# Seven pairs of row tiles instead of six go through Strassen's products, with loads and operations around them reordered

**Profile.** One profiled execution on the slowest core, in us unless ns is written; L12 is line 12 of the kernel. 1 busy time (PEld: TensorE's weight loads), 2 busy tenths in 40 slices (PEclk: granted clock), 3 DMA queues, 4 the chain that ended last, 5 costly groups with the idle time before them and its releaser, 6 DMA issues.

```text
span 223.6 us, 3196 instructions
## 1 busy us (share of the span) xinstructions
PE 216.2 (97%) x1164; PEld 185.8 (83%) x1164; DVE 166.5 (74%) x224; ACT 65.9 (29%) x100; POOL 124.2 (56%) x91
## 2 busy tenths in 40 slices
PE   8899998999999999999999999999999999999993
PEld 7699997898888988898778888888888888888882
DVE  7177999997659528985479599958986588569574
ACT  2434573552011016144236222222222222222100
POOL 1049335300000000508894999989997997997424
PEclk9699999999999999999999999999999999999999
DMA  5996999920000000010202101994485247126703
GB/s 174 359 271 209 390 346 386 367 95 0 0 0 1 3 0 0 0 36 14 94 3 91 49 0 47 310 292 153 142 269 203 78 150 272 63 63 226 248 29 141
DMA packets 17182, 31.15 MB, mean 139 GB/s; under 512 B 4176, under 2 KB 4432, under 8 KB 17168
## 3 DMA queue, kind: packets, MB, share of 16 engines
q1 hardware_dynamic: 15552, 27.28, 36.1%
q10 hardware_dynamic: 1616, 3.69, 4.8%
HBM read 22.57 MB, written 8.39 MB: 138 GB/s over the span
## 4 chain that ended last, share of the span: by engine, by line
PE 84%; DMA 4%; DVE 3%; POOL 3%; SPq 3%; issue 2%; ACT 0%; DVEq 0%
PE bank L1104 51%; PE bank L1089 20%; PE bank L1020 7%; PE ps_score_t L1039 4%; DMA mix_w<-cond_w_dram 4%; POOL one_hot_assign L497 2%; SPq L291 1%; DVE bias_rows L728 1%; POOL y_lo L440 1%; PE ps_score L1050 1%; SPq L274 1%; PE ps_score L1104 1%; DVE y_all L736 1%; DVE mix_w L715 1%; ACT y_hi L581 0%
## 5 line engine op out<-in xcount | busy, mean ns | idle before, releaser
L440 POOL TENSOR_TENSOR y_lo<-y_all,y_hi 128x1024 fp32r<-128x1024 f32 x7 | 17.1, 2441 | 76.1 <-ACT y_hi L581 76.1
L464 POOL TENSOR_TENSOR y_lo<-y_all,y_hi 128x512 fp32r<-128x512 f32 x32 | 46.1, 1445 | 10.5 <-ACT y_hi L678 10.2
L678 ACT ACTIVATE y_hi<-y_all 128x512 fp32r<-128x512 f32 x32 | 20.2, 632 | 63.3 <-PE bank L1104 59.8
L1104 PE MATMUL bank<-t_hi,y_hi 128*128 128x512 f32 x96 | 37.5, 390 | 0.0
L1104 PE MATMUL bank<-t_lo,y_hi 128*128 128x512 f32 x96 | 37.3, 389 | 0.0
L1104 PE MATMUL bank<-t_hi,y_lo 128*128 128x512 f32 x96 | 37.3, 389 | 0.0
L1020 PE MATMUL bank<-mix_w,y_all 128*128 128x128 f32 x256 | 32.9, 286 | 2.0 <-DMA mix_w<-cond_w_dram 1.2
L1020 PEld LDWEIGHTS bank<-mix_w,y_all 128*128 128x128 f32 x256 | 31.5, 200 | 2.9 <-DMA mix_w<-cond_w_dram 1.5
L581 ACT ACTIVATE y_hi<-y_all 128x1024 fp32r<-128x1024 f32 x16 | 17.0, 1060 | 40.1 <-DVE y_all L736 22.0
L1104 PE MATMUL bank<-B_hi,y_hi 128*128 128x512 f32 (+1 forms) x72 | 27.8, 387 | 0.0
L1104 PE MATMUL bank<-B_lo,y_hi 128*128 128x512 f32 (+1 forms) x72 | 27.6, 383 | 0.0
(11 more groups left out here) (112 smaller groups left out, 380.1 us busy)
## 6 DMA issues: line engine op xcount, KB each, us to landing
out_dram<-y_all SPq DMA_DIRECT2D x25, 256.0 KB, 2.8
y_all<-x_dram SPq DMA_DIRECT2D x11, 512.0 KB, 8.9
y_all<-x_dram SPq DMA_DIRECT2D x18, 256.0 KB, 3.3
b_raw<-ffn_w_dram SPq DMA_DIRECT2D x4, 1024.0 KB, 7.5
y_all<-x_dram ACTq DMA_DIRECT2D x4, 512.0 KB, 4.9
more<-x_dram SPq DMA_DIRECT2D x7, 256.0 KB, 3.2
x_parked<-x_dram SPq DMA_DIRECT2D x4, 256.0 KB, 4.6
mix_w<-x_dram SPq DMA_DIRECT2D x3, 256.0 KB, 3.2
```

The source lines that it names most:

```text
L440: eng.tensor_tensor(y_lo[i // 2 % 2][:, k, :, :], y_all[:, i, :, :], y_hi[i // 2 % 2][:, k, :, :].bitcast(F32), ALU.subtract).then_inc(sig ...
L464: pool.tensor_tensor(lo, left_source(product), hi.bitcast(F32), ALU.subtract).then_inc(left_lo, 1)
L678: act.activation(left_parts(product)[0], left_source(product), ACT.Copy).then_inc(left_hi, 1)
L1104: mm = pe.matmul(bank[:, columns], a[:, c, :], b[:, c, columns], start=(c == 0 and m == 0), stop=(c == HC - 1 and m == 2))
```

**Old kernel.**

| | before |
|---|---|
| median of 3 runs (lowest, highest) | 225.24 us (224.94, 225.33) |
| the profiled execution's own time | 225.35 us |
| its span | 223.6 us |
| TensorE matmul busy | 216.2 us (97%) |
| VectorE busy | 166.5 us (74%) |
| GpSimd busy | 124.2 us (56%) |
| ScalarE busy | 65.9 us (29%) |
| chain that ended last, TensorE's share | 84% |
| DMA moved | 31.15 MB, mean 139 GB/s |

**Task.**

```python
w = weights[subjects]                       # (32, 64, 64), gathered
b = biases[subjects]
y = einsum('bct,bcd->bdt', x, w) + transpose(b, (0, 2, 1))
rows = y.reshape(-1, 1024)                  # 2048 rows
dots = softmax(rows @ centroids.T / 0.1)    # 64 clusters
hits = dots > 0.01
query_sel = any(hits, axis=1)
row_sel = any(hits, axis=0)[assignments]
dense = rows @ weight.T + bias              # 2048 x 1024 x 1024
out = x + where(query_sel[:, None] & row_sel[None, :], dense, 0)
```

**Change tried.**

- Pair 4 (tiles 8 and 9) moves from the plain products to Strassen's; one pair is left plain. Its parked blocks, their masks and additions go.
- Without the plain products of pair 4, the mixing of tiles 12 to 15, the differences and splits of weights, the scores and the first products stand closer together, in a new order on TensorE, VectorE, ScalarE and GpSimd. The matmuls that count the hits and spread the mask stand two products later.
- The load of the assignments moves from behind five tile loads to ahead of tile 1, with the centroids; GpSimd makes its one-hot form before its first split.
- The two gathers of tile 0's matrices are issued by two engines, each after one register load.
- The weight blocks are loaded behind the tiles 5, 6, 9 and 10 in place of 4, 6, 8 and 9.
- The 9 warm-up matmuls are of 512 columns in fp32r in place of 128 columns in fp32, with one more after the last bias matmul.

```diff
@@ -16,6 +16,7 @@
 P = 128
 BANK = 512
 WARM_UP = 9
+WARM_BETWEEN = (0, 0, 0, 1)
 
 THRESHOLD = 0.01
 TEMPERATURE = 0.1
@@ -32,11 +33,11 @@
 
 
 
-PLAIN = [3, 4]
-PAIR_ORDER = [6, 7, 0, 1, 2, 5]
+PLAIN = [3]
+PAIR_ORDER = [6, 7, 0, 1, 2, 4, 5]
 PRODUCTS = [("P1", 6), ("P2", 6), ("P1", 7), ("P2", 7), ("P5", 6), ("P5", 7), ("P6", 6), ("P6", 7), ("P1", 0), ("P2", 0)]
 PRODUCTS += [(p, s) for p in ("P7", "P4", "P3") for s in (6, 7)]
-for _s, _t in ((0, 1), (1, 2), (2, 5)):
+for _s, _t in ((0, 1), (1, 2), (2, 4), (4, 5)):
     PRODUCTS += [("P5", _s), ("P1", _t), ("P6", _s), ("P2", _t), ("P7", _s), ("P4", _s), ("P3", _s)]
 PRODUCTS += [(p, 5) for p in ("P5", "P6", "P7", "P4", "P3")]
...
@@ -56,7 +57,7 @@
 SPLIT_AT = {product: n for n, product in enumerate(SPLITS)}
 
 
-PARTS_FREE = {10: 3, 11: 4, 12: 7, 13: 8}
...
@@ -73,14 +74,13 @@
 FINISHED += [("C12", 5)]
 
 FREED_AFTER = {"P1": "E1", "P2": "C11", "P6": "EV", "P5": "X", "P7": "C22", "P4": "C21", "P3": "C12"}
-PARKED_LATE = {0: [("D21", 3), ("D22", 3)], 1: [("D11", 4), ("D12", 4)], 2: [("D21", 4), ("D22", 4)]}
+PARKED_LATE = {0: [("D21", 3), ("D22", 3)]}
 
 PLAIN_FINISHED = [(b, s) for s in PLAIN for b in ("D11", "D12", "D21", "D22")]
 
 X_BY_ACT = 5
 BLOCKS = ("C11", "C22", "C21", "C12")
-
-PLAIN_PRODUCTS = [(b, PLAIN[0]) for b in ("D11", "D21", "D12", "D22")] + [(b, PLAIN[1]) for b in ("D12", "D22", "D11", "D21")]
+PLAIN_PRODUCTS = [(b, PLAIN[0]) for b in ("D11", "D21", "D12", "D22")]
 TURN_OF = {}
 for _b in BLOCKS:
     for _s in [s for b, s in FINISHED if b == _b] + [5] * (_b in ("C22", "C21")):
...
-                    subj_i[0:1, first * PER:(first + tiles) * PER], engines=[mybir.EngineType.SP], min_val=0, max_val=S - 1,
-                    skip_runtime_bounds_check_because="subjects are indices of the table")
+                values = subjects_at_places(mybir.EngineType.SP, first * PER, tiles * PER)
                 return {first + n: values[n * PER:(n + 1) * PER] for n in range(tiles)}
...
+                    gather(sp, i, h, subject)
 
             sp.dma_start(subj_i[:, :], subjects[0, :].partition_broadcast(K)).then_inc(subj_loaded, 16)
             sp.dma_start(x_tile(0)[:, 0:T // 2], x_rows[0:P, 0:T // 2]).then_inc(first_x_loaded, 16)
             sp.wait_ge(subj_loaded, 16)
-            subjects_at = subjects_of(0, 2)
-            load_mix_w(0, subjects_at[0])
-            load_mix_w(1, subjects_at[1])
+
+            gather(sp, 0, 0, subjects_at_places(mybir.EngineType.SP, 0, 1)[0])
+            load_mix_w(1, subjects_of(1, 1)[1])
             for i in range(2, TILES):
...
                 load_mix_w(i, subjects_at[i])
-                if i == 4:
+                if i == 5:
                     load_w(sp, "B11")
                 if i == 6:
                     sp.wait_ge(assign_ready, 1)
                     load_w(sp, "B21")
-                if i == 8:
+                if i == 9:
                     load_w(sp, "B12")
-                if i == 9:
+                if i == 10:
                     sp.wait_ge(bias_spread, 4)
...
@@ -403,22 +410,19 @@
             store("C21", 7)
             store("C12", 6)
             store("C12", 7)
-            for s, t in ((0, 1), (1, 2), (2, 5)):
+            for s, t in ((0, 1), (1, 2), (2, 4), (4, 5)):
                 load_c22(s)
                 if t != 5:
-                    load_c11(2 if t == 1 else 5)
+                    load_c11(PAIR_ORDER[PAIR_ORDER.index(t) + 1])
                 store("C11", t)
                 load_c21(s)
                 load_c12(s)
-                first, second = PARKED_LATE[s]
-                store_parked(*first)
-                if t != 5:
-                    load_parked(*PARKED_LATE[t][0])
+                if s == 0:
+                    store_parked("D21", 3)
                 store("C22", s)
                 store("C21", s)
-                store_parked(*second)
-                if t != 5:
-                    load_parked(*PARKED_LATE[t][1])
+                if s == 0:
+                    store_parked("D22", 3)
                 store("C12", s)
             load_c12(5)
             load_c22(5)
...
@@ -492,15 +496,14 @@
                 a12 = y_half(2 * s, 1)
                 pool.tensor_tensor(a12, a12, y_half(2 * s, 0), ALU.subtract).then_inc(s_made["S4"], 1)
 
-            lower(pool, 0, y_lo_even)
             pool.wait_ge(assign_loaded, 16)
             pool.tensor_scalar(one_hot_assign[:, :], assign_i[:, :], number[:, 0:1], None, ALU.is_equal).then_inc(assign_ready, 1)
+            lower(pool, 0, y_lo_even)
             for i in range(2, 8, 2):
                 lower(pool, i, y_lo_even)
             split_w(pool, "B21", 1)
             lower(pool, 8, y_lo_even)
-
-            pool.wait_ge(y_lo_even, 6)
+            lower(pool, 10, y_lo_even)
             lower(pool, 12, y_lo_even)
...
             lower_left(("P5", 7))
+            lower_left(("P6", 6))
             make_s3(7)
             make_s2(7)
-            lower_left(("P6", 6))
             lower_left(("P6", 7))
             lower_left(("P1", 0))
...
@@ -604,17 +607,18 @@
                 part = slice(2 * h, 2 * h + 2)
                 act.activation(w_hi[name][:, part, :], w_raw[name][:, part, :], ACT.Copy).then_inc(w_rounded[name], 1)
 
+            act.wait_ge(subj_loaded, 16)
+            gather(act, 0, 1, subjects_at_places(mybir.EngineType.Activation, 1, 1)[0])
             bias_from_psum(0)
 
             load_x(act, 2)
             bias_from_psum(1)
-            load_x(act, 3)
             bias_from_psum(2)
             bias_from_psum(3)
-            load_x(act, 4)
+            load_x(act, 3)
             act.wait_ge(cent_loaded, 16)
             act.activation(cent_parts[:, :, 0, :], cent_raw.rearrange("p (c k) -> p c k", k=K), ACT.Copy).then_inc(cent_hi_ready, 1)
-            act.dma_start(assign_i[:, :], assignments[0, :].partition_broadcast(K)).then_inc(assign_loaded, 16)
+            load_x(act, 4)
             upper(0)
             upper(1)
...
@@ -652,20 +656,20 @@
             exponentials(4)
             upper(10)
             upper(11)
+
+            act.wait_ge(w_diff["T1"], 2)
+            round_w("T1", 0)
+            upper(12)
+            round_w("T1", 1)
+            upper(13)
             scores_from_psum(5)
             exponentials(5)
-
-            act.wait_ge(plain_done, 6)
-            act.wait_ge(w_diff["T1"], 2)
-            round_w("T1", 0)
-            round_w("T1", 1)
+            upper(14)
+            scores_from_psum(6)
+            upper(15)
             act.wait_ge(w_diff["T2"], 2)
             round_w("T2", 0)
             round_w("T2", 1)
-            upper(12)
-            upper(13)
-            upper(14)
-            upper(15)
...
-            scores_from_psum(6)
             upper_left(("P5", 6))
             exponentials(6)
             scores_from_psum(7)
-            exponentials(7)
             upper_left(("P5", 7))
             upper_left(("P6", 6))
+            exponentials(7)
             upper_left(("P6", 7))
 
             act.wait_ge(product_done, AT["P2", 7] + 1)
             act.wait_ge(w_diff["T3"], 2)
             round_w("T3", 0)
             round_w("T3", 1)
+            upper_left(("P1", 0))
+            upper_left(("P2", 0))
             act.wait_ge(w_diff["T4"], 2)
             round_w("T4", 0)
             round_w("T4", 1)
-            upper_left(("P1", 0))
-            upper_left(("P2", 0))
...
@@ -898,44 +901,39 @@
             park("D12", 3)
             diff_w("T3", "B22", "B12", 0, ["=T1", "B12"])
             diff_w("T3", "B22", "B12", 1, ["=T1", "B12"])
+            diff_w("T2", "B22", "T1", 0, ["=T3", "B22"])
             park("D22", 3)
-            lower(dve, 10, y_lo_even)
+            diff_w("T2", "B22", "T1", 1, ["=T3", "B22"])
             lower(dve, 11, y_lo_odd)
-            diff_w("T2", "B22", "T1", 0, ["=T3", "B22"])
-            diff_w("T2", "B22", "T1", 1, ["=T3", "B22"])
-            park("D12", 4)
             add_cond_bias(12)
-            diff_w("T4", "B21", "T2", 0, ["B21"])
-            centre(5)
-            diff_w("T4", "B21", "T2", 1, ["B21"])
-            find_hits(5)
-            park("D22", 4)
             add_cond_bias(13)
-            split_w(dve, "T1", 0)
-            split_w(dve, "T1", 1)
-            park("D11", 4)
-            split_w(dve, "T2", 0)
-            split_w(dve, "T2", 1)
-            park("D21", 4)
             dve.wait_ge(parked_ready, 4 * len(PLAIN))
             dve.tensor_tensor(ffn_bias[:, BANK:2 * BANK], ffn_bias[:, BANK:2 * BANK], ffn_bias[:, 0:BANK],
                               ALU.subtract).then_inc(bias_diff, 1)
             lower(dve, 13, y_lo_odd)
+            diff_w("T4", "B21", "T2", 0, ["B21"])
+            centre(5)
             add_cond_bias(14)
             add_cond_bias(15)
+            find_hits(5)
             lower(dve, 15, y_lo_odd)
+            split_w(dve, "T1", 0)
+            split_w(dve, "T1", 1)
             centre(6)
             find_hits(6)
+            take_e1(6)
```

(87 more changed lines are left out.)

**Estimate beforehand.** The prediction took TensorE to bound the kernel, busy for 216.2 of 223.6 us. Its terms summed as 225.2 - 2.7 (matmuls) - 1.0 (tile 9's wait) - 1.0 (start) + 0.5 (stalls) = 221.0 us, range 219.3 to 223.3.

**After the run.** Run time went up by 2.6%.

The changed kernel takes 231.3 us (median of 4 runs, 231.09 to 231.70), the kernel before 225.29 us beside it. The ratio is 1.0264, with a 95% interval of 1.0243 to 1.0286: slower by 6.0 us, where 4.2 us less were forecast. Ratios rest on the fast runs alone and can differ a little from the quotient of two medians. Its profiled execution took 231.4 us, with a span of 229.6 us.

The account below looks back on a forecast made before the run.

Parts of the forecast that it names:

- Twelve matmuls fewer: Products' stage on TensorE: a pair takes 84 matmuls by Strassen in place of 96 plainly, worth 2.7 us.
- I count 0.5 us of stalls: Stage losing 21 us of plain products: VectorE reaches T3's and T4's splits just as TensorE wants P7 and P4; 0.5 us lost.
- 1.68 us for a split of T1 to T4: VectorE's weight work under the plain products: 1.68 us taken for each half of T1 to T4.
- The strongest rival: VectorE's and GpSimd's in-order work overfills the shortened stage; TensorE stands some 5 us, clock falls, 226.5 us; slower given 0.07.
- The start: First mix and tile 0's matrices: 1.0 us counted as gained of some 1.8, though tile 1 loads behind 512 KB more.
- The denser warm-up: Ahead of the first mix: may keep TensorE's clock at 2.4 GHz; part of the start's 1.0 us.
- The wait at tile 9: TensorE idle between 30 and 40 us, behind one-hot form and gather; loading the assignments first gains 1.0 us.
- the earlier one-hot form: GpSimd's mask form, ending at 20.15 us, holds later loads; assignments loaded first shorten tile 9's wait by 1.0 us.
- GpSimd's load falls in the steady pairs: GpSimd, busy 19.11 of 20 us in the products' stage, gets less from a Strassen pair without parked blocks, so it holds.

**Why the forecast was wrong.**

The main cause of the outcome is that the seventh Strassen pair, with the new order around it, took away the 21 us of plain products that kept TensorE busy during VectorE's work on the weights and stood between most of that work and GpSimd's on pairs 6 and 7. Both now run side by side: operations with two SBUF inputs on VectorE wait for GpSimd's reads and the other way round, 10.0 us of VectorE's time in this stage against 4.1 before. TensorE loses 6.2 us more behind the plain products, against 2.7 us of matmuls saved. With the start as before and only the pair and its order changed, the kernel took 232.3 us, 2.6% above the one before: the whole loss. With GpSimd doing a quarter of nine operations of this stage it took 228.1 us, and the waits of TensorE for VectorE's results past 90 us were gone, though VectorE's program was untouched: 3.6 of the 6.2 us hang on these nine operations. With the nine only writing, and GpSimd about as busy (20.9 of 25 us, 21.5 in the changed kernel), the four splits of T1 and T2 took 4.8 us in place of 8.5, TensorE was idle for 0.4 us between 85 and 110 us in place of 3.5, and 1.6 us came off the end.

The Trainium skill, "SBUF — State Buffer", section "Who interferes with whom", says that a DVE instruction with two SBUF inputs contends with a GpSimd instruction that reads SBUF, and not with one that only writes it. It says that a reduction does not contend, and that what the two engines share is an exclusive lock, so that whoever issues first blocks the other. The traces agree: a split takes 1.21 us alone or beside writes and up to 3.4 beside reads, the added reductions took 1.21 us each beside GpSimd's reads, and GpSimd's operations grew from 1.3 to 2.3 us in turn.

The forecast was 4.2 us down and the result 6.0 up, 10.2 us apart. By TensorE's times in the two traces 3.7 us of that lie before the end of pair 3's plain products (2.0 gained in the forecast, 1.7 lost), 5.7 us in the part behind them, and 0.8 us after the last matmul. Point by point:

- Twelve matmuls fewer, 2.7 us: right. They follow each other at 0.227 us, and the steady pairs run at the same pace as before.
- "I count 0.5 us of stalls" in the stage that loses the plain products: this is the main step that failed; it was 6.2 us. The count took VectorE's operations at fixed durations and looked at GpSimd's load only in the steady pairs. It quoted 1.68 us for a split of T1 to T4 as a price; that is a mean of five splits at 1.2 us and three that met GpSimd, at 1.7 to 3.4 us. The count had no slack to take that.
- The strongest rival, that the in-order work of VectorE and GpSimd doesn't fit the shortened stage, came nearer, but not in its particulars. It had some 5 us of waiting ahead of the products of T3 and T4, a falling clock and 226.5 us. The waits came earlier, with the scores, the hits and the mask of pairs 6 and 7, the granted clock stayed at 1.00 in them, and the time was 231.3 us. That the two engines block each other is not in it.
- The start, "1.0 us" gained of 1.8: wrong in sign. The first mix came 2.15 us later (9.96 us against 7.81). The gather given to ScalarE's queue behind its loads was issued at 4.59 us and landed 5.3 us later. How much of the delay is due to that is open: with it back on the sync engine the mix started at 9.08 us, but the changed kernel run again, otherwise the same, at 9.20. The denser warm-up, which was to keep the clock up, did not: TensorE waited 2.5 us behind it, and the granted clock between 10 and 12 us was 0.50 (0.72 before). The first mix took 3.40 us (3.61 before). The changed start alone cost 1.4 us in the kernel before. In the changed kernel it cost nothing that can be measured.
- The wait at tile 9, 1.0 us: it went and nothing was gained, since it was not what held TensorE. In both kernels the first plain product started 0.1 us behind the end of a weight split of VectorE's, which took 3.4 us as it met GpSimd's split of B21 (2.49 us). Without the wait at tile 9, TensorE waited 1.2 us there. Nor is the earlier one-hot form shown as the reason that the wait went: in the run with the start as before it was gone too.
- That GpSimd's load falls in the steady pairs: right (29.9 us busy between 160 and 200 us, 36.7 before), and worth nothing, as TensorE was the limit there already.

What stays open: with the nine operations light, TensorE still took 152.0 us from pair 3's last plain product to its last matmul, where the kernel before less its 2.7 us would take 149.4. The profile shows 1.6 of these 2.7 us as idle: 0.9 us ahead of the score matmuls and 0.7 us for a low part of GpSimd's. They were not taken apart further; the other operations of GpSimd still read beside VectorE there. The seventh pair and the new order were changed together in every run, and whether a better order of the two engines would win the loss back was not tried. The 0.8 us after the last matmul are not explained either.

**What to carry to other kernels.**

Before taking out work that costs time on the busiest engine, look at what it hides: which work of two other engines it covers, and which it keeps apart in time. Price an operation by what runs beside it: a mean over a mixed group hides several prices, here 1.2 us alone and up to 3.4 us beside GpSimd, and the change may move more of them to the higher ones. Where VectorE and GpSimd both read from SBUF, give the turn in which they meet as much care as the amount of work. A wait on the busiest engine is worth removing only if nothing else ends right behind it: here the wait at tile 9 went, and VectorE's split held TensorE in its place.

**What the runs showed of the hardware.**

With four reductions added to VectorE's program, 4.8 us in all, the changed kernel's TensorE took 1.6 us more behind the plain products, and part of even that was not their own. TensorE waited 2.4 us for one result of VectorE's, and the granted clock behind it fell, as a window of that run shows:

```profile
106.80:111.00 4.20, 4.20 (x11) 2.78 (x12) 4.06 (x6) 0.51 (x1) 1.95 (x2) 0.59 0.00 0
```

The matmuls' starts were 0.43 us apart (1.2 GHz) from 108.25 to 110.38 us in place of 0.227, which cost about another microsecond. In the changed kernel the waits were at most 1.3 us there, and the clock stayed at 1.00.
